# Feed-forward slots of a sandwich layer: the output norms spread over five iterations, both applied by ScalarE

**Profiler page.** How to read it: one execution, slowest core, us unless ns; L and a number is a source line. 1 busy time by engine, 2 the same in 40 slices (tenths; PEclk the granted TensorE clock), 3 DMA queues, 4 the chain that set the end, 5 groups by cost and what they waited for, 6 DMA issues and landing times. The chain is left out here.

```text
span 607.5 us, 16798 instructions
## 1 busy us (share of the span) xinstructions
PE 472.6 (78%) x5162; PEld 303.5 (50%) x5168; DVE 418.0 (69%) x2068; ACT 322.5 (53%) x870; POOL 414.8 (68%) x899
## 2 busy tenths in 40 slices
PE   8868699999999999999999886887398576586000
PEld 3434326555566655555566553553298565575000
DVE  6996687988888889888888745755046455555530
ACT  2657037888888878888888861100246333332120
POOL 4899006888888868888888974787215666655654
PEclk9999757999999999999999998657599777776655
DMA  4557512453445544442120000223741222220000
GB/s 128 154 159 222 142 27 56 125 143 96 119 130 127 113 108 127 122 108 60 34 51 4 3 3 0 71 78 129 245 138 41 91 92 80 88 85 17 17 15 0
DMA packets 68832, 53.89 MB, mean 89 GB/s; under 512 B 10975, under 2 KB 63488, under 8 KB 68744
## 3 DMA queue, kind: packets, MB, share of 16 engines
q1 hardware_dynamic: 54440, 36.15, 22.2%
q10 hardware_dynamic: 11360, 10.36, 5.5%
q0 software_dynamic: 2944, 6.32, 3.0%
HBM read 23.64 MB, written 23.91 MB: 78 GB/s over the span
## 5 line engine op out<-in xcount | busy, mean ns | idle before, releaser
L1125 DVE CUSTOM_DVE_ANT_0 added<-psS,maskq 128x256 bf16<-128x256 f32 x512 | 200.5, 414 | 35.4 <-PE psS L966 21.8
L1321 ACT ACTIVATE probs<-psST 128x512 f32<-128x512 f32 x240 | 143.6, 598 | 40.7 <-PE psST L1002 38.3
L1002 PE MATMUL psST<-qst,kst 50*128 50x128 bf16 x992 | 101.0, 222 | 0.0
L966 PE MATMUL psS<-kst,qst 48*128 48x256 bf16 x448 | 91.5, 286 | 2.6 <-DVE rowmax L1125 1.5
L1023 PE MATMUL psPV<-probs,vst 128*10 128x128 f32 x1984 | 79.9, 277 | 10.7 <-POOL probs L1236 8.4
L1233 POOL TENSOR_SCALAR_AFFINE_SELECT probs<-probs 128x256 f32<-128x256 f32 x150 | 61.3, 409 | 4.8 <-ACT probs L1321 4.5
L1236 POOL TENSOR_SCALAR_AFFINE_SELECT probs<-probs 128x256 f32<-128x256 f32 x150 | 61.9, 413 | 0.0
L1904 ACT ACTIVATE y<-y,shift,rstd 128x128 f32<-128x128 f32 x44 | 18.1, 482 | 79.2 <-POOL shift L1845 79.2
L1023 PEld LDWEIGHTS psPV<-probs,vst 128*10 128x10 f32 x1984 | 43.8, 91 | 25.9 <-issue 16.6
L966 PEld LDWEIGHTS psS<-kst,qst 48*128 48x128 bf16 x448 | 25.1, 95 | 62.9 <-issue 36.4
L1002 PEld LDWEIGHTS psST<-qst,kst 50*128 50x128 bf16 x992 | 55.7, 95 | 0.0
(11 more groups left out here) (224 smaller groups left out, 1119.4 us busy)
## 6 DMA issues: line engine op xcount, KB each, us to landing
by_expert<-blank ACTq DMA_DIRECT2D x19, 514.0 KB, 5.0
tile<-by_expert SPq DMA_DIRECT2D x11, 514.0 KB, 3.9
q_parts<-early SPq DMA_DIRECT2D x8, 384.0 KB, 2.6
k_parts<-early SPq DMA_DIRECT2D x8, 384.0 KB, 2.7
qst<-q_parts SPq DMA_DIRECT2D x32, 96.0 KB
kst<-k_parts SPq DMA_DIRECT2D x32, 96.0 KB
w1s<-w1hi SPq DMA_DIRECT2D x11, 256.0 KB, 2.9
w1s<-w1lo SPq DMA_DIRECT2D x11, 256.0 KB, 3.4
```

The costliest lines, as they stand in the source:

```text
L966: last = nc.tensor.matmul(bank[:, a], q, kst[rows, slot, ring(n - 1, 2)], start=True, stop=True)
L1002: last = nc.tensor.matmul(bank[:, a, side * P:(side + 1) * P], kst[rows, slot, ring(n - 1 + side)], qst[rows, slot, ring(n)], start=not ma ...
L1125: taken = nc.vector.tensor_tensor_reduce(added[:, 2 * (g % 2) + a], psS[g % 2][:, a], mask, 1.0, NEG * 4, ALU.add, ALU.max, rowmax[:, n.mo ...
L1321: nc.scalar.activation(probs[:, g ^ 1], psST[g % 2][:].rearrange("p a c -> p (a c)"), ACT.Exp, scale=SCALE).then_inc(s_exp.sem, 1)
```

**Starting point.**

| | us |
|---|---|
| median of 3 runs | 614.08 (613.73 to 617.77) |
| profiled execution, its own time | 609.26 |
| span of its profile | 607.5 |
| busy: PE / DVE / ACT / POOL | 472.6 / 418.0 / 322.5 / 414.8 |
| router and moves | about 375 to 428 |
| first tile transposed, first output matmuls | 434.29, 444.72 |
| last indirect store issued | 600.05 |

**Computes.**

```python
def _layer_norm(x, gamma, beta, eps=1e-12):
    mu = jnp.mean(x, axis=-1, keepdims=True)
    var = jnp.mean(jnp.square(x - mu), axis=-1, keepdims=True)
    return (x - mu) * jax.lax.rsqrt(var + eps) * gamma + beta

def _L0_ffn_ref(hidden_states, W_router, W1, b1, Wo, bo, ln_gamma, ln_beta):
    x = hidden_states.reshape(-1, H)                      # 4096 rows of 128
    expert_idx = jnp.argmax(x @ W_router, axis=-1)        # one of 4 experts
    h = jax.nn.gelu(jnp.einsum('th,ehi->tei', x, W1) + b1, approximate=False)
    onehot = jax.nn.one_hot(expert_idx, E, dtype=x.dtype)
    intermediate = jnp.einsum('te,tei->ti', onehot, h)    # 512 wide
    y = intermediate @ Wo + bo + x
    return _layer_norm(y, ln_gamma, ln_beta).reshape(B, S, H)

x = x + _layernorm(_L0_attn_ref(_layernorm(x), ...))
x = x + _layernorm(_L0_ffn_ref(_layernorm(x), ...))       # _layernorm: eps 1e-5, no gamma or beta
```

**Modification.** Each step of the two output norms gets its own iteration, so that a slot is stored five iterations after its hidden blocks instead of three. ScalarE now applies the first norm too, as a scale and a shift per row, two tiles after each of the first two gelus; the second norm's tiles follow the last two gelus. VectorE multiplies by gamma and adds beta in two operations of 128x512, adds the output bias (before on GpSimd), adds epsilon and computes the shifts. GpSimd keeps the powers and the transfers. Buffers y1 and y2 are doubled, the tile ring goes from 6 to 8, and in the router the filler matmuls move behind the ranks and the next chunk's logits (four become five), and the places are found ahead of the next norm's application. The diff, without the renaming of parameters and the counts of semaphores:

```diff
@@ -70,7 +70,7 @@
 SIGN = (1.0, -1.0, 1.0, -1.0)
 FIRST_ROW = (0.0, PAIR_ROWS - 1.0, 1.0 * PAIR_ROWS, 2.0 * PAIR_ROWS - 1.0)
 FIRST_SLOT = (0.0, PAIR_SLOTS - 1.0, 1.0 * PAIR_SLOTS, 2.0 * PAIR_SLOTS - 1.0)
-TILE_RING = 6
+TILE_RING = 8
 W_RING = 3
 EPS = 1e-5
 LN_EPS = 1e-12
...
@@ -208,20 +208,19 @@
         for t in range(CT):
             self.nc.vector.bn_stats(self.stats[:, t], self.rows[:, n.times(CT, t), D:2 * D]).then_inc(self.s_st.sem, 1)
         dve.wait_ge(self.s_st.sem, self.s_st.after(n, CT))
-        dve.wait_ge(self.s_rs.sem, self.s_rs.after(n - 2, 1))
+        dve.wait_ge(self.s_rs.sem, self.s_rs.after(n - 2))
         stand(dve, self.s_pass)
         for t in range(CT):
             self.nc.vector.bn_aggr(self.mv[:, n.mod(2), t], self.stats[:, t]).then_inc(self.s_st.sem, 1)
+        dve.wait_ge(self.s_st.sem, self.s_st.after(n, 2 * CT))
+        self.nc.vector.tensor_scalar(self.ve[:, n.mod(2)], self.mv[:, n.mod(2), :, 1], EPS, None, ALU.add)\
+            .then_inc(self.s_st.sem, 1)
 
     def deviations(self, pool, n):
         u = n.mod(2)
         pool.wait_ge(self.s_st.sem, self.s_st.after(n))
-        pool.wait_ge(self.s_rs.sem, self.s_rs.after(n - 1))
-        self.nc.gpsimd.tensor_tensor(self.ve[:], self.mv[:, u, :, 1], self.eps_col[:], ALU.add)\
-            .then_inc(self.s_rs.sem, 1)
-        pool.wait_ge(self.s_rs.sem, self.s_rs.after(n, 1))
         pool.wait_ge(self.s_xf.sem, self.s_xf.after(n - 2))
-        self.nc.gpsimd.tensor_tensor(self.rstd[:, u], self.ve[:], self.mhalf[:], ALU.pow).then_inc(self.s_rs.sem, 1)
+        self.nc.gpsimd.tensor_tensor(self.rstd[:, u], self.ve[:, u], self.mhalf[:], ALU.pow).then_inc(self.s_rs.sem, 1)
 
     def apply(self, dve, n):
         u = n.mod(2)
...
@@ -1440,17 +1439,19 @@
         xhi = sb("xhi", [D, 2, SLOT], F32R)
         xlo = sb("xlo", [D, 2, SLOT], F32R)
         hT = sb("hT", [P, 2, IT, SLOT])
-        XF = sb("XF", [P, 2, CT, D])
         stats = sb("fstats", [P, 2, CT, 6])
         mv2 = sb("mv2", [P, 2, CT, 2])
         mv3 = sb("mv3", [P, 2, CT, 2])
-        ve = sb("ve", [P, 2, CT])
+        ve2 = sb("ve2", [P, 2, CT])
+        ve3 = sb("ve3", [P, 2, CT])
         rstd2 = sb("rstd2", [P, 2, CT])
         rstd3 = sb("rstd3", [P, 2, CT])
-        mrstd = sb("mrstd", [P, CT])
+        shift2 = sb("shift2", [P, 2, CT])
         shift3 = sb("shift3", [P, 2, CT])
-        y1 = sb("y1", [P, CT, D])
-        y2 = sb("y2", [P, CT, D])
+        y0 = sb("y0", [P, CT, D])
+        y1 = sb("y1", [P, 2, CT, D])
+        y2 = sb("y2", [P, 2, CT, D])
+        y3 = sb("y3", [P, CT, D])
         y4 = sb("y4", [P, 2, CT, D])
         y5 = sb("y5", [P, 2, CT, D])
         res = sb("res", [P, 2, CT, D])
...
@@ -1570,11 +1572,11 @@
             turned(chunk(0))
             logits(chunk(0))
             for c in range(NCH):
-                keep_warm(nc, psY[1][:], filler, 4)
                 ranks(chunk(c))
                 if c + 1 < NCH:
                     turned(chunk(c + 1))
                     logits(chunk(c + 1))
+                keep_warm(nc, psY[1][:], filler, 5)
             keep_warm(nc, psY[1][:], filler, 24)
 
             def transposed(n):
...
@@ -1666,9 +1668,9 @@
                 choose(c)
                 if (c + 3).live:
                     norm.statistics(dve, c + 3)
+                places(c)
                 if (c + 2).live:
                     norm.apply(dve, c + 2)
-                places(c)
 
             def over_experts(t):
                 return t.unsqueeze(1).broadcast_to([P, NS, t.shape[1]])
...
@@ -1741,35 +1743,39 @@
             map_slots()
             map_biases()
 
-            def statistics(sig, n, which, source, mv):
+            def statistics(sig, n, which, source, mv, eps, ve):
+                u = n.mod(2)
                 for t in range(CT):
                     nc.vector.bn_stats(stats[:, which, t], source(t)).then_inc(sig.sem, 1)
                 dve.wait_ge(sig.sem, sig.after(n, CT))
                 stand(dve, s_pass_dve)
                 for t in range(CT):
-                    nc.vector.bn_aggr(mv[:, n.mod(2), t], stats[:, which, t]).then_inc(sig.sem, 1)
+                    nc.vector.bn_aggr(mv[:, u, t], stats[:, which, t]).then_inc(sig.sem, 1)
+                dve.wait_ge(sig.sem, sig.after(n, 2 * CT))
+                nc.vector.tensor_scalar(ve[:, u], mv[:, u, :, 1], eps, None, ALU.add).then_inc(sig.sem, 1)
+
+            def shift(sig, rs, n, mv, rstd, into):
+                u = n.mod(2)
+                dve.wait_ge(rs.sem, rs.after(n))
+                nc.vector.scalar_tensor_tensor(out=into[:, u], in0=mv[:, u, :, 0], scalar=-1.0, in1=rstd[:, u],
+                                               op0=ALU.mult, op1=ALU.mult).then_inc(sig.sem, 1)
 
             def low(n):
                 u = n.mod(2)
                 dve.wait_ge(s_hi.sem, s_hi.after(n))
                 nc.vector.tensor_tensor(xlo[:, u], psT[u][:], xhi[:, u].bitcast(F32), ALU.subtract).then_inc(s_lo.sem, 1)
 
-            def scaled(n):
+            def affine(n):
                 u = n.mod(2)
-                dve.wait_ge(s_rs2.sem, s_rs2.after(n))
-                for t in range(CT):
-                    last = nc.vector.scalar_tensor_tensor(out=y2[:, t], in0=y1[:, t], scalar=mv2[:, u, t, 0:1],
-                                                          in1=gamma[:], op0=ALU.subtract, op1=ALU.mult)
-                last.then_inc(s_y2.sem, 1)
                 dve.wait_ge(s_y2.sem, s_y2.after(n))
+                nc.vector.tensor_tensor(y3[:], y2[:, u], gamma[:].unsqueeze(1).broadcast_to([P, CT, D]),
+                                        ALU.mult).then_inc(s_y4.sem, 1)
+                dve.wait_ge(s_y4.sem, s_y4.after(n, 1))
                 dve.wait_ge(s_y5.sem, s_y5.after(n - 2))
-                for t in range(CT):
-                    last = nc.vector.scalar_tensor_tensor(out=y4[:, u, t], in0=y2[:, t], scalar=rstd2[:, u, t:t + 1],
-                                                          in1=beta[:], op0=ALU.mult, op1=ALU.add)
-                last.then_inc(s_y4.sem, 1)
+                nc.vector.tensor_tensor(y4[:, u], y3[:], beta[:].unsqueeze(1).broadcast_to([P, CT, D]),
+                                        ALU.add).then_inc(s_y4.sem, 1)
                 dve.wait_ge(s_y4.sem, s_y4.after(n))
-                dve.wait_ge(s_rs3.sem, s_rs3.after(n - 2))
-                statistics(s_st3, n, 1, lambda t: y4[:, u, t], mv3)
+                statistics(s_st3, n, 1, lambda t: y4[:, u, t], mv3, EPS, ve3)
 
             def result(n):
                 u = n.mod(2)
...
@@ -1780,23 +1786,29 @@
                   .then_inc(s_res.sem, 1)
 
             def summed(n):
-                u = n.mod(2)
+                u, r = n.mod(2), n.k % TILE_RING
                 dve.wait_ge(s_Y.sem, s_Y.after(n))
-                dve.wait_ge(s_XF.sem, s_XF.after(n))
-                nc.vector.tensor_tensor(y1[:], psY[u][:].rearrange("p (t d) -> p t d", t=CT), XF[:, u], ALU.add)\
+                nc.vector.tensor_tensor(y0[:], psY[u][:].rearrange("p (t d) -> p t d", t=CT), tile[:, r, :, 0:D],
+                                        ALU.add).then_inc(s_y.sem, 1)
+                dve.wait_ge(s_y.sem, s_y.after(n, 1))
+                dve.wait_ge(s_y2.sem, s_y2.after(n - 2))
+                nc.vector.tensor_tensor(y1[:, u], y0[:], bob[:].unsqueeze(1).broadcast_to([P, CT, D]), ALU.add)\
                   .then_inc(s_y.sem, 1)
                 dve.wait_ge(s_y.sem, s_y.after(n))
-                dve.wait_ge(s_rs2.sem, s_rs2.after(n - 2))
-                statistics(s_st2, n, 0, lambda t: y1[:, t], mv2)
-
-            for i in range(-1, NS + 4):
+                statistics(s_st2, n, 0, lambda t: y1[:, u, t], mv2, LN_EPS, ve2)
+
+            for i in range(-1, NS + 5):
                 n = nth_slot(i)
                 if (n + 1).live:
                     low(n + 1)
+                if (n - 4).live:
+                    shift(s_sh3, s_rs3, n - 4, mv3, rstd3, shift3)
+                if (n - 5).live:
+                    result(n - 5)
                 if (n - 2).live:
-                    scaled(n - 2)
+                    shift(s_sh2, s_rs2, n - 2, mv2, rstd2, shift2)
                 if (n - 3).live:
-                    result(n - 3)
+                    affine(n - 3)
                 if (n - 1).live:
                     summed(n - 1)
 
...
@@ -1819,30 +1831,6 @@
                 if (c + 3).live:
                     norm.deviations(pool, c + 3)
                 move(c)
-
-            def deviations(sig, n, which, mv, eps, rstd):
-                u = n.mod(2)
-                pool.wait_ge(sig.sem, sig.after(n - 1))
-                nc.gpsimd.tensor_tensor(ve[:, which], mv[:, u, :, 1], eps[:], ALU.add).then_inc(sig.sem, 1)
-                pool.wait_ge(sig.sem, sig.after(n, 1))
-                nc.gpsimd.tensor_tensor(rstd[:, u], ve[:, which], mhalf[:], ALU.pow).then_inc(sig.sem, 1)
-
-            def with_bias(n):
-                u, r = n.mod(2), n.k % TILE_RING
```

(100 more changed lines are left out.)

**Effect.** Change in run time: -7.6%.

The changed kernel takes 568.75 us (median of 4 runs, 566.74 to 570.91), the kernel before beside it 614.73 us (613.73 to 617.77). The ratio is 0.9245, with a 95% interval of 0.9197 to 0.9293: 46 us less.

The account below looks back on a forecast made before the run. A GpSimd-VectorE ring was taken to set the 13.8 us slot; afterwards VectorE's list, 8.8 us with hand-offs. Slots save 35 us, drain costs and savings of about 5 cancel, router 1 to 2: 614 - 36 = 578 us, range 566 to 594.

Parts of the forecast that it names:

- The ring between GpSimd and VectorE sets the old period: Inside one slot: power, scale, statistics, power, shift, four stores, next power alternate between the engines, setting 13.8 us, not TensorE.
- VectorE would lead at 8.2 us: Full pipeline after the change: VectorE's passes, statistics, tiny operations and waits sum to about 8.2 us, the longest engine list.
- hand-offs would make it 8.8 us a slot: Full pipeline: hand-offs between engines raise the slot period from VectorE's about 8.2 us to 8.8 us.
- I had 7.3 for it: GpSimd's list per slot after the change: stores 5.2 plus two powers 2.1, 7.3 us.
- ready an iteration ahead: Norm steps in the slots: every step consumes what an earlier iteration left, so engines overlap; no separate size given.
- Seven slots would save 5 us each, 35 us: Slot stage: slots from the fourth on, about seven, save 5 us each, 35 us.
- One more iteration and shorter ones would cancel: Pipeline drain: one more iteration costs about 5 us; two iterations shorter than the present 13 us give back about 5.
- The router would give 1 to 2 us: Router: ranks ahead of the filler matmuls and less GpSimd work save 1 to 2 us.
- TensorE might stay at the lower clock: Slots: at a granted clock of 0.75 a slot needs some 10 to 11 us, time near 593 us; no separate chance.
- The new order might tie ScalarE, VectorE and TensorE into another long ring: Interleaved norm tiles on ScalarE make a ring as long as the old; fifth drain iteration adds 7 us: 621; slower 0.03.

**Why the prediction was right on the time, and which steps missed.**

**The cause.** The kernel got 46 us faster because the steps of the two norms no longer follow each other inside one iteration. Before, a slot took 13.8 us, in which GpSimd waited 3.7 us for VectorE's statistics and VectorE 3.9 us for GpSimd's power, in turn. After, a slot takes 7.58 us; over 50 us of the full pipeline GpSimd waited for another engine once, 0.8 us, and VectorE's waits came to 0.6 us a slot. With the new staging and the bias and epsilon additions given back to GpSimd, the time was 578.5 us and the slot stage 131.1 us, against 165.8 before and 118.3 after: 34.7 of 47.5 us come from the staging without those additions. With those additions moved and the old staging kept, the time was 608.39 us and the stage 157.6: 8.2 us. The remaining 4.6 us came only with both; that shorter lists pay fully only where a list sets the period is my reading of it, and no run shows it apart. "Staging" here means the five iterations with ScalarE's first norm, VectorE's shifts, the doubled buffers and the ring of eight together; of these only the ring was tried by itself. An estimate from the traces speaks against the first norm on ScalarE as a cause of its own: in a ring inside one slot a shift of 0.16 us, four ScalarE tiles (1.65 us for the second norm before) and two VectorE passes of 0.69 make 3.2 us, as much as the 2.06 and 1.14 us of scaling that they replace.

**The ring between GpSimd and VectorE sets the old period: right.** With eight tile buffers and nothing else changed, the kernel before kept its 13.8 us a slot, and only TensorE's waits changed their name: the waits for tiles (4.6 us a slot) followed from the ring and were not its cause. TensorE's clock did not set the period either. In that same run a slot took 13.79 us at a granted clock of 1.00 (469.06 to 482.85) and 13.80 us at a mean of 0.75 (496.90 to 510.70).

**VectorE would lead at 8.2 us, and hand-offs would make it 8.8 us a slot: wrong.** GpSimd leads with 7.58 us: four stores with their issue, 5.2, two powers, 2.04, and about 0.3 more of issue. I had 7.3 for it, nearly right. VectorE's list is 7.4 us: apart from its one wait, its instructions start within 0.15 us of each other's end, and the 1.6 us that I allowed for small operations and waits was twice too much. Hand-offs cost next to nothing. Not every result is ready an iteration ahead, as I had it: VectorE's shift needs a power that GpSimd has just finished, but it waited only 0.20 us for it in the slot shown. That GpSimd's list is the period was shown by lengthening it: bias and epsilon back on GpSimd took the slot from 7.58 to 9.64 us, with GpSimd again free of waits and VectorE with less to do.

**Seven slots would save 5 us each, 35 us: both factors too small.** There are nine intervals between stores, not seven, and they fell from 122.5 to 69.1 us, 5.9 us each: 53.4 us.

**One more iteration and shorter ones would cancel: wrong in its place.** The deeper pipeline costs at the front: from the first transposition to the first store it takes 40.2 instead of 33.8 us, 6.4 us more. The other kernels agree: 32.7 and 32.8 us where a slot is stored three iterations after its hidden blocks, 39.9 to 40.2 where it is five. The end, from the store of slot 9 on, is 0.5 us shorter.

**The router would give 1 to 2 us: not seen.** In the profiled execution the first tile is transposed 4.9 us later than before. With the filler matmuls and the finding of the places put back in their old order, the changed kernel took 567.35 us (ratio to before 0.9221, interval 0.9159 to 0.9284), against 0.9245 (0.9197 to 0.9293) with the new one: no difference that can be measured. What less GpSimd work in the router gives was not tried by itself. One line of the chain of waits in that execution stands out, a wait of VectorE for the last chunk's logits, which before was 2.65 us:

```profile
413.91 6.97 another core or an unknown queue
```

The trace names no releaser for it. TensorE's record of these logits ends at 416.99 us, and VectorE starts at 420.90; what lay between stays open.

Together: 53.4 - 6.4 + 0.5 = 47.5 us in the slots, less 4.9 us of later start, is 42.5 us between the two profiled executions, and 46 us between the medians. The prediction had 36 us and 578 us, against 568.75 measured. That it came so near is in part luck: the slots gave 18.4 us more than foreseen, and the longer front, the later start of the slots and the gain that the router did not give took some 12 of them back.

**TensorE might stay at the lower clock: did not happen.** At 487.5 to 502.6 us the granted clock is 1.00, where it was about 0.75 before; TensorE is busy for 12.8 of 15.1 us, and the output matmuls take 3.73 instead of 4.24 to 4.31 us.

**The new order might tie ScalarE, VectorE and TensorE into another long ring: did not happen with eight tile buffers, but nearly.** With seven the kernel took 597.0 us and a slot 14.6 us: store, load, transposition and the next store became a ring of their own. That was the real danger of the deeper pipeline, and the prediction did not name it.

**What moving the bias is worth.** An addition of 128x512 took 1.17 us on GpSimd and 0.69 us on VectorE, 1.7 times as long. The page "GPSIMD Engine Reference" of the Trainium skill (section "Engine selection") advises VectorE for elementwise work and calls GpSimd about twice as slow with two inputs; the traces agree roughly.

**What to carry to other kernels.**

When two engines wait for each other in turn within every iteration, count the wait of each: here 3.9 and 3.7 us of 13.8 were alternation, and spreading the steps over iterations removed nearly all of it; taking 2.1 us of work a slot off one engine shortened the slot by only 1.0 us and left both waits. The new period can then be read off in advance as the longest engine's list without hand-off costs (7.58 us here). A deeper pipeline wants more buffers at its start: two more iterations came with two more tile buffers here, and with one of the two missing, 28 of the 46 us were lost again.

**What the runs showed of the hardware that I had not expected.**

VectorE's small operations were held up beside GpSimd's 128x512 addition. With the bias back on GpSimd, VectorE's shift of 128x4 took 1.15 us, from 504.31 on, while the addition ran from 504.27 on; without the addition beside it, in the same slot, it took 0.16 us. VectorE's timeline and then GpSimd's:

```profile
504.31 1.15 DVE L1759 SCALAR_TENSOR_TENSOR shift<-mv,rstd 128x4 f32<-128x4 f32 x1 [0.60 <-POOL rstd L1854]
```

```profile
504.27 1.17 POOL L1845 TENSOR_TENSOR XF<-tile,bob 128x512 f32<-128x512 f32 x1
```

In the kernel before, the same overlap lengthened VectorE's four scaling operations to 2.06 us. In its last two slots, which had no such addition beside them, they took 1.14, and so they did with bias and epsilon on VectorE in the old staging:

```profile
571.19 1.14 DVE L1761 SCALAR_TENSOR_TENSOR y<-y,mv,gamma 128x128 f32<-128x128 f32 x4 [6.50 <-POOL rstd L1828]
```

So the bias on GpSimd cost more than its own 1.17 us: VectorE lost 0.9 us beside it. The page "SBUF — State Buffer" of the Trainium skill (section "Who interferes with whom") states that a VectorE instruction with two SBUF inputs contends with a GpSimd instruction that reads SBUF; VectorE's shift and scaling and GpSimd's addition all have two, and the traces agree.
